# An attention, graph and LSTM kernel: the LSTM products of one-token sequences from fp32 to three fp32r passes

## The diff under test

The p = 1 products become three fp32r passes each. So h2 is kept as a high and a low part in place of one fp32 copy: ScalarE's relu now writes h2 back in place, and GpSimd makes both parts, in the LSTM's order, with two instructions per group. The weights of p = 1 are split by GpSimd in turn 5 of the first stage. The room in SBUF comes from x1's rows, which go to DRAM and are loaded again per unit, and from a single buffer for q.

```diff
--- before.py
+++ after.py
@@ -70,10 +70,10 @@
         gate_mm, gate_ready = sems2("gate_mm"), sems2("gate_ready")
-        h2_cols = sb("h2_cols", [D, n_cols])
-        x1_rows = sb("x1_rows", [D, n_cols])
+        x1_rows = nc.dram_tensor("x1_rows", (D, n_cols), F32).ap()
+        h2_parts = sb("h2_parts", [D, 2, n_cols], F32R)
         ident = sb("ident", [D, D])
-        w_in1 = sb("w_in1", [D, 4 * D])
+        w1_parts = sb("w1_parts", [D, 2, 4 * D], F32R)
         w_hi = sb("w_hi", [D, 3, 2, 4 * D], F32R)
         w_lo = sb("w_lo", [D, 3, 2, 4 * D], F32R)
@@ -93,7 +93,7 @@
             xt = s1("xt", [D, 2, GW])
-            q_sb = s1("q_sb", [D, 2, GW])
+            q_sb = s1("q_sb", [D, GW])
             v_sb = s1("v_sb", [D, 4, GW])
             sc = s1("sc", [D, 2, GW])
             pr = s1("pr", [D, 2, GB, GW])
@@ -139,7 +139,7 @@
             xt_in = [sem("xt_in0"), sem("xt_in1")]
             xr_in = [sem("xr_in0"), sem("xr_in1")]
             w_in = [sem("w_in0"), sem("w_in1s")]
-            w1_in = sem("w1_in")
+            w1_hi_done, w1_split = sem("w1_hi_done"), sem("w1_split")
             x1_kept = [sem("x1_kept0"), sem("x1_kept1")]
             setup_dve = sem("setup_dve")
             mask_ready = sem("mask_ready")
@@ -160,14 +160,15 @@
             rstd_ready, x1_ready = sem("rstd_ready"), sem("x1_ready")
             y1_mm, y1_ready, h1_mm, h1_added, h1_ready = (
                 sem("y1_mm"), sem("y1_ready"), sem("h1_mm"), sem("h1_added"), sem("h1_ready"))
-            y2_mm, y2_ready, h2_mm, h2_added, h2_ready = (
-                sem("y2_mm"), sem("y2_ready"), sem("h2_mm"), sem("h2_added"), sem("h2_ready"))
+            y2_mm, y2_ready, h2_mm, h2_added, h2_ready, h2_hi_ready, h2_lo_ready = (
+                sem("y2_mm"), sem("y2_ready"), sem("h2_mm"), sem("h2_added"), sem("h2_ready"), sem("h2_hi_ready"), sem("h2_lo_ready"))
             def holds(it, lag):
                 return not isinstance(it, int) or 0 <= it - lag < groups
             FIRST_SPLIT = 3
+            W1_TURN = 5
             def in_parts(it):
@@ -215,6 +216,9 @@
             def cols(g, width=GW):
                 return bass.ds(g * width, width)
+
+            def h2_place(part, g):
+                return h2_parts[:, part, cols(g)].rearrange("p (t b) -> p b t", b=GB)
             def phase1_sync(sp):
                 def body(it, j):
@@ -232,8 +236,6 @@
                             sp.dma_start(dst, src).then_inc(consts_in, 16)
                     if isinstance(it, int) and 1 <= it <= 3:
-                        if it == 3:
-                            sp.dma_start(w_in1[:], w_ih[:, 0]).then_inc(w1_in, 16)
                         for n in (2 * it - 2, 2 * it - 1):
                             need(sp, w_split, n - 1)
                             src = (w_ih if n % 2 == 0 else w_hh)[:, 1 + n // 2]
@@ -241,13 +243,15 @@
                     if holds(it, 2):
                         need(sp, res_ready, passed)
                         sp.dma_start(xr[:, j % 2], x_rows[:, bass.ds(at2, GW)]).then_inc(xr_in[j % 2], 16)
+                    if fixed and it == W1_TURN - 1:
+                        sp.wait_ge(w_split, 5)
+                        sp.dma_start(w_raw[:, 0], w_ih[:, 0]).then_inc(w_in[0], 16)
                 sp.dma_start(wq[:], w_qkv).then_inc(wq_in, 16)
                 iterations(sp, body)
                 body(groups + 1, (groups + 1) % UNROLL)
                 for s in x1_kept:
                     sp.wait_ge(s, 16 * (groups // 2))
-                sp.wait_ge(w1_in, 16)
             N_CONSTS = 9
@@ -281,7 +285,7 @@
                         of = slice(b * D, (b + 1) * D)
                         for h in range(HEADS):
                             rows = slice(HD * h, HD * h + HD)
-                            mm = nc.tensor.matmul(psum[:, h, of], q_sb[rows, m % 2, of], k_sb[m % 2][rows, of],
+                            mm = nc.tensor.matmul(psum[:, h, of], q_sb[rows, of], k_sb[m % 2][rows, of],
                                                   start=False, stop=(b == GB - 1))
                     mm.then_inc(score_mm, 1)
@@ -352,8 +356,10 @@
                 def lstm_product(c, k, gate):
-                    nc.tensor.matmul(psum[:, BANK[c][gate], :], w_in1[:, gate * D:(gate + 1) * D],
-                                     h2_cols[:, cols(UB // GB * c + k)], start=True, stop=True).then_inc(gate_mm[c], 1)
+                    for n, (w_part, x_part) in enumerate(((0, 0), (1, 0), (0, 1))):
+                        mm = nc.tensor.matmul(psum[:, BANK[c][gate], :], w1_parts[:, w_part, gate * D:(gate + 1) * D],
+                                              h2_parts[:, x_part, cols(UB // GB * c + k)], start=(n == 0), stop=(n == 2))
+                    mm.then_inc(gate_mm[c], 1)
                 def body(it, j):
                     def turn(use):
@@ -417,8 +423,8 @@
                     pe.wait_ge(h2_added, last - 3)
                     first_layer_y(*of(2), banks[4])
                     first_layer_h(*of(3), banks[6])
-                    pe.wait_ge(w1_in, 16)
-                    pe.wait_ge(h2_ready, 2 * (UB // GB))
+                    pe.wait_ge(w1_split, 1)
+                    pe.wait_ge(h2_lo_ready, 2 * (UB // GB))
                     lstm_product(0, 0, GATE_I)
                     pe.wait_ge(att_ready, last)
                     first_layer_h(*of(2), banks[5])
@@ -469,8 +475,8 @@
                 def copy_of_q(g, m, of):
                     act.wait_ge(q_mm, g + 1)
-                    need(act, score_mm, g - 1)
-                    nc.scalar.activation(q_sb[:, m % 2, :], of, ACT.Copy, scale=float(HD) ** -0.5).then_inc(q_ready, 1)
+                    need(act, score_mm, g)
+                    nc.scalar.activation(q_sb[:], of, ACT.Copy, scale=float(HD) ** -0.5).then_inc(q_ready, 1)
                 def copy_of_k(g, m, of):
                     act.wait_ge(k_mm, g + 1)
@@ -493,8 +499,7 @@
                 def relu_of_h2(g, m):
                     act.wait_ge(h2_added, g + 1)
-                    nc.scalar.activation(h2_cols[:, cols(g)].rearrange("p (t b) -> p b t", b=GB),
-                                         h2a[:, m % 2, :].rearrange("p (b t) -> p b t", b=GB), ACT.Relu).then_inc(h2_ready, 1)
+                    nc.scalar.activation(h2a[:, m % 2, :], h2a[:, m % 2, :], ACT.Relu).then_inc(h2_ready, 1)
                 def copy_of_ot(g, m, of):
                     act.wait_ge(pv_mm, g + 1)
@@ -693,7 +698,7 @@
                 def add_h2_bias(g, m, of):
                     dve.wait_ge(h2_mm, g + 1)
-                    need(dve, h2_ready, g - 1)
+                    need(dve, h2_lo_ready, g - 1)
                     nc.vector.tensor_tensor(h2a[:, m % 2, :].rearrange("p (b t) -> p b t", b=GB),
                                             of.rearrange("p (b t) -> p b t", b=GB),
                                             bias1[:].unsqueeze(1).to_broadcast([D, GB, D]),
@@ -825,18 +830,36 @@
                     nc.gpsimd.tensor_tensor(x_parts[:, 1, :], xt[:, m % 2, :], x_parts[:, 0, :].bitcast(F32),
                                             ALU.subtract).then_inc(x_split, 1)
+                def split_h2(g, m):
+
+                    h2 = h2a[:, m % 2, :].rearrange("p (b t) -> p b t", b=GB)
+                    pool.wait_ge(h2_ready, g + 1)
+                    nc.gpsimd.tensor_copy(h2_place(0, g), h2).then_inc(h2_hi_ready, 1)
+                    pool.wait_ge(h2_hi_ready, g + 1)
+                    nc.gpsimd.tensor_tensor(h2_place(1, g), h2, h2_place(0, g).bitcast(F32), ALU.subtract).then_inc(h2_lo_ready, 1)
+
                 def body(it, j):
                     if holds(it, 4):
                         norm(*lagged(it, j, 4))
+                    if isinstance(it, int) and it == W1_TURN:
+                        pool.wait_ge(w_in[0], 16 * 4)
+                        nc.gpsimd.tensor_copy(w1_parts[:, 0, :], w_raw[:, 0, :]).then_inc(w1_hi_done, 1)
+                        pool.wait_ge(w1_hi_done, 1)
+                        nc.gpsimd.tensor_tensor(w1_parts[:, 1, :], w_raw[:, 0, :], w1_parts[:, 0, :].bitcast(F32),
+                                                ALU.subtract).then_inc(w1_split, 1)
                     if not isinstance(it, int) or FIRST_SPLIT <= it + 1 < groups:
                         split_x(*lagged(it, j, -1))
                     if holds(it, 3):
                         residual(*lagged(it, j, 3))
+                    if holds(it, 6):
+                        split_h2(*lagged(it, j, 6))
                 pool.wait_ge(ones_ready, 1)
                 iterations(pool, body)
                 for g in range(groups - 3, groups):
                     norm(g, g % UNROLL)
+                for g in range(groups - 5, groups):
+                    split_h2(g, g % UNROLL)
         with ExitStack() as ctx:
@@ -859,12 +882,14 @@
             unit_neg_mean = s2("unit_neg_mean", [D, 2 * GB])
             unit_nmr = s2("unit_nmr", [D, 2 * GB])
             out_sb = s2("out_sb", [D, 2, GW])
```

(23 more changed lines are left out.)

## The program it belongs to

```python
# x: (64, 128, 128) = batch, node, feature; adj: (128, 128)
x = layernorm(x + attention(x, W, adj))            # 4 heads, masked by adj; its result is "x1"
h = relu(adj @ (x @ Wg0 + bg0))                    # per batch
h = relu(adj @ (h @ Wg1 + bg1))                    # "h2"
for p in 1, 2, 3, 4:                               # LSTM over windows of p tokens, weights of its own
    wins = h[:, :128 // p * p].reshape(-1, p, 128)
    last = lstm(Wih[p-1], Whh[p-1], bih[p-1], bhh[p-1], wins)   # gates: x_t @ Wih.T + h @ Whh.T + bias
    h[:, p-1::p] = last                            # replaces each window's last token
out = layernorm(x1 + h)
```

## The kernel as it stood

| | before |
|---|---|
| time, median of 3 | 509.74 us (509.14 to 509.75) |
| the profiled execution's own time | 510.42 us |
| its span | 508.5 us |
| TensorE (PE) busy | 458.2 us, 90% |
| its weight loads (PEld, overlap PE) | 381.4 us, 75% |
| VectorE (DVE) busy | 416.4 us, 82% |
| ScalarE (ACT) busy | 374.3 us, 74% |
| GpSimd (POOL) busy | 122.6 us, 24% |
| chain that ended last | PE 44%, DVE 22%, ACT 22%, issue 9%, POOL 1% |

### Profiler output for the unedited kernel

How to read it: one execution, slowest core, us unless ns; L and a number is a source line. 1 busy time by engine, 2 the same in 40 slices (tenths; PEclk the granted TensorE clock), 3 DMA queues, 4 the chain that set the end, 5 groups by cost and what they waited for, 6 DMA issues and landing times.

```text
span 508.5 us, 10858 instructions
## 1 busy us (share of the span) xinstructions
PE 458.2 (90%) x3629; PEld 381.4 (75%) x3644; DVE 416.4 (82%) x1015; ACT 374.3 (74%) x764; POOL 122.6 (24%) x171
## 2 busy tenths in 40 slices
PE   6788999999999979979989999899999899999881
PEld 3566788887878766657989588887779895889870
DVE  3889999999999987467777899777998577997675
ACT  1466788888888897766667867788766888666874
POOL 2755454444544322110000204000204002021004
PEclk9899999999999999999999999999999899999895
DMA  5502211121112110100000000002000010000022
GB/s 151 178 11 92 77 64 63 64 64 63 62 62 76 68 45 28 37 0 0 2 1 1 1 1 2 0 1 84 0 0 0 0 49 34 0 0 0 0 82 84
DMA packets 10834, 19.66 MB, mean 39 GB/s; under 512 B 1584, under 2 KB 2480, under 8 KB 10800
## 3 DMA queue, kind: packets, MB, share of 16 engines
q1 hardware_dynamic: 8496, 15.03, 8.9%
q10 hardware_dynamic: 2304, 4.20, 2.2%
HBM read 10.83 MB, written 4.19 MB: 30 GB/s over the span
## 4 chain that ended last, share of the span: by engine, by line
PE 44%; DVE 22%; ACT 22%; issue 9%; ACTq 1%; POOL 1%; DMA 1%; DVEq 0%; SPq 0%; POOLq 0%
PE psum L1011 12%; PE psum L1013 8%; ACT k_or_gates L918 8%; PE psum L284 3%; DVE sc L635 3%; ACT out_sb L1110 3%; PE psum L344 3%; PE psum L351 3%; DVE fc L939 3%; PE psum L302 3%; ACT pr L462 2%; DVE cell L942 2%; ACT tanh_c L925 2%; PE psum L278 2%; PE psum L328 2%
## 5 line engine op out<-in xcount | busy, mean ns | idle before, releaser
L918 ACT ACTIVATE k_or_gates<-psum,b_lstm 128x256 f32<-128x256 f32 (+2 forms) x312 | 151.9, 560 | 22.6 <-PE psum L1013 13.3
L1011 PE MATMUL psum<-h_split,w_hi 128*128 128x256 f32 (+2 forms) x576 | 142.3, 313 | 13.8 <-ACT k_or_gates L918 10.5
L1011 PEld LDWEIGHTS psum<-h_split,w_hi 128*128 128x128 f32 x576 | 101.2, 193 | 19.5 <-ACT k_or_gates L918 12.5
L1013 PE MATMUL psum<-h_step_split,w_hi 128*128 128x256 f32 (+2 forms) x384 | 93.5, 315 | 4.0 <-DVE h_step_split L969 3.7
L1011 PE MATMUL psum<-h_split,w_lo 128*128 128x256 f32 (+2 forms) x288 | 87.6, 310 | 0.0
L925 ACT ACTIVATE tanh_c<-cell 128x512 f32<-128x512 f32 (+2 forms) x88 | 45.2, 514 | 50.7 <-DVE cell L942 33.5
L1013 PEld LDWEIGHTS psum<-h_step_split,w_hi 128*128 128x128 f32 x384 | 65.7, 189 | 9.6 <-DVE h_step_split L969 4.9
L1013 PE MATMUL psum<-h_step_split,w_lo 128*128 128x256 f32 (+2 forms) x192 | 58.5, 311 | 0.0
L1011 PEld LDWEIGHTS psum<-h_split,w_lo 128*128 128x128 f32 x288 | 55.7, 193 | 1.5 <-issue 0.2
L462 ACT ACTIVATE pr<-sc 128x512 f32<-128x512 f32 x64 | 38.8, 640 | 18.4 <-DVE sc L635 18.4
L1232 POOL TENSOR_TENSOR h_split<-h_all,h_split 128x512 fp32r<-128x512 f32 x8 | 13.0, 1629 | 162.9 <-DVE h_split L961 162.9
(11 more groups left out here) (92 smaller groups left out, 843.3 us busy)
## 6 DMA issues: line engine op xcount, KB each, us to landing
xt<-x_cols SPq DMA_DIRECT2D x16, 256.0 KB, 2.9
xr<-x_rows SPq DMA_DIRECT2D x16, 256.0 KB, 2.7
x_rows<-x ACTq DMA_DIRECT2D x16, 256.0 KB, 3.2
out<-out_sb SPq DMA_DIRECT2D x6, 512.0 KB, 2.6
out<-out_sb SPq DMA_DIRECT2D x4, 256.0 KB, 2.0
w_raw<-w_ih SPq DMA_DIRECT2D x3, 256.0 KB, 3.4
w_raw<-w_hh SPq DMA_DIRECT2D x3, 256.0 KB, 3.8
w_in<-w_ih SPq DMA_DIRECT2D x1, 256.0 KB, 4.4
```

What stands on the lines that cost most here:

```text
L918: nc.scalar.activation(gates[c][:, gate, 0:n], psum[:, BANK[c][gate], 0:n], ACT.Tanh if gate == GATE_G else ACT.Sigmoid, bias=b_lstm[:, p ...
L1011: return nc.tensor.matmul(shaped(bank, slot)[:, batches], weights, h_view(h_split[c][:, x_part], slot)[:, batches], **flags)
L1013: return nc.tensor.matmul(bank, weights, h_step_split[c][:, x_part, 0:n], **flags)
```

## On the chip

The edit cost 0.90% of the run time.

The kernel after takes 513.91 us (median of 6, 513.05 to 514.38) beside 509.35 us before: a ratio of 1.0090, 95% interval 1.0075 to 1.0105. It is slower by 4.6 us, where 6 us less was forecast.

The account below looks back on a forecast made before the run. TensorE was taken to bound the LSTM turns: 4.5 us from three loop turns, 1 us from the first pair's products and 0.5 us from the relu sum to 6 us, giving 503.8 us, between 499.0 and 509.5.

Parts of the forecast that it names:

- the split's price of nothing: Attention stage: GpSimd's added split of h2, about 3.3 us a group, fits its 6.1 us idle time and costs nothing.
- The cost of a product: LSTM one-token products: fp32 0.86 us, three fp32r passes 0.68 us, so each product gives back 0.18 us.
- TensorE runs without a gap from the end of one turn into the next: LSTM turns: the chain of waits goes through TensorE alone during one-token products; 48 shorter products save 2.1 us per turn there.
- the 4.5 us counted for shorter products in the loop turns: Three LSTM loop turns: 1.5 us each of the 2.1 us of TensorE time saved reaches the end.
- The gain in the drain: Attention stage's drain and just behind: 1 us from the first pair's twelve products, about 0.5 us from h2's contiguous relu.
- The split is free in the steady groups: Attention stage: GpSimd idles 6.1 us per group and its output is wanted well after it is ready, so no cost.
- The price of the split itself: GpSimd's two scattered passes per group: about 3.3 us, taken from its scattered subtraction of 1629 ns.
- Nothing for the split in the drain: Attention stage's drain: the last splits are done some microseconds before the third slot asks for them, so no cost.
- The rival: Busier GpSimd disturbs VectorE or delivers its residual late, 1 us in some ten groups, about 514 us; slower given 0.18.

## Looking back

### Why the prediction was wrong

**The main cause of the loss is GpSimd's split of h2 at the end of the attention stage.** With that split left out, and the relu writing the high part itself, the kernel took 508.95 us instead of 513.91, the same as before the change (ratio 0.9994, 0.9979 to 1.0008). The step of the prediction that failed is the split's price of nothing, carried from the steady groups into the drain; it cost 4.9 us there. Two mechanisms share it:

- *A queue.* GpSimd took its operations in the order of the program. In the last turn the two passes of one group's split, from 187.42 to 190.19 us, stood ahead of the norm of group 13, whose moments came at 187.40 us. ScalarE's drain begins with the rows that this norm scales, and they started at 191.92 us instead of 189.78. With the norm put ahead of that one split they started at 189.59 us, and the kernel took 512.56 us, 1.7 us less.
- *A hold-up of VectorE.* In the drain four of VectorE's operations on SBUF started while a GpSimd operation ran and ended only after it: a cast of 0.43 us took 1.65 and 1.37 us, products of 0.69 us took 1.17 and 1.77 us, all on the chain to the end, 3.7 us together. With the last five groups' splits left out they took 0.43 and 0.69 us again, and the kernel took 509.90 us, 3.5 us less than with them. The Trainium skill ("SBUF — State Buffer", section "Who interferes with whom") says that VectorE's casts and its operations with two SBUF inputs can need a port that GpSimd shares, and that the second to start then waits for the first. The trace agrees: the bias add with one input in PSUM kept its 0.69 us. It agrees the other way round too: a GpSimd subtraction that started at 209.26 us, beside a VectorE product begun at 209.00, took 1.83 us where others took 1.53 to 1.56.

The queue struck a second time. The low part of the LSTM's first h, which GpSimd makes, stood behind the drain's five splits: its input was ready at 211.37 us and it ran from 222.64 to 224.36. TensorE, which needs it for the LSTM's third slot, stood idle for 2.07 us until then, and the granted clock showed 0.58, 0.50 and 0.64 from 222 to 234 us. This wait is not on the chain itself: the second half of that slot waited for VectorE's late high part until 227.4 us in any case. What it cost beside the hold-up of VectorE no run separates. With the idle stretches filled by matmuls into a bank that nothing reads, the clock stayed at 1.00 and the fourth slot's gates came 1.2 us earlier in the trace; in the time no more than 0.3 to 0.5 us of it appeared, less than the uncertainty.

Point by point:

- *The cost of a product* was right: three products fell from 2.57 to 2.06 us, 0.17 us for each, against 0.18 forecast.
- *"TensorE runs without a gap from the end of one turn into the next"* held for one loop turn of three, and the 4.5 us counted for shorter products in the loop turns were wrong. It was read from the first loop turn and taken for all three. There, 0.4 us came back (26.01 to 25.61 us from the first one-token product to the fourth slot's gates), and no more, because the chain then left TensorE for ScalarE and VectorE between 294.5 and 299.4 us; in the other two, nothing came back (26.82 to 26.88, 26.83 to 26.80). Before the change the chain of the second turn already ran from the first cell product to the third slot through VectorE and ScalarE, 11.45 us, and TensorE waited there for the high part of h. This was visible in the trace of the kernel before.
- *The gain in the drain*, forecast as 1 us of products and 0.5 us of relu: the relu did fall from 1.13 to 0.63 us. Of the products' 1 us, 0.45 us showed when the split was left out, from the normalized rows to the last bias add. In that run the next stretch then grew by 0.73 us at a clock of 0.78, and nothing was left.
- *The split is free in the steady groups* was right: a late relu of h1 in the steady turns came at 173.05 us instead of 173.22, with GpSimd 2.7 us busier per group.
- *The price of the split itself* was put at 3.3 us per group, from a subtraction of 1629 ns called scattered; measured were 2.7 us. That row did not show what it was taken for: the operation took 1.28 us the one time that no VectorE operation held it up (at 208.41 us) and 1.65 to 1.81 us the other seven times, each begun while VectorE made a product. So the trace before already had the mutual hold-up in it, on VectorE's side too: a product of 0.69 us took 0.99 us at 221.23 us, begun while GpSimd worked until 221.66.
- *Nothing for the split in the drain* was the step that turned the sign. For the steady turns the prediction set GpSimd's idle time against it and said that what it makes is wanted well after it is ready; for the drain it looked only at when the last splits are done, not at what stands behind them on GpSimd or runs beside them on VectorE. Before the change, in a steady turn, the norm ended 6.3 us ahead of the normalized rows; in the last turn these come right after the copies of the transposed probabilities, and the norm ended 0.5 us ahead of them. Likewise, GpSimd's idle time per group says nothing about the drain, where five splits meet a VectorE that is on the chain.
- *The rival*, a busier GpSimd that disturbs VectorE or delivers its residual late, named the right engine, but 1 us in each of some ten steady groups was the wrong place: there nothing was lost. That its 514 us is nearly the measured time is luck; the loss was 4.9 us in the one drain.

The passes as such are worth little here: with three passes and without the split the kernel ran at the old time, with or without the reload of x1. With fp32 products put back in the kernel after, it took 1.6 us longer, at the edge of what the intervals tell apart; the trace shows 0.4 us of it in the first loop turn and 0.6 us in the drain, and the same 227.9 us from the first loop turn to the end.

### What to carry to other kernels

Price work on a side engine in the fill and the drain too, not only in the steady turn: there the order of its work and the slack are different, and 2.8 us of "free" work stood ahead of a norm that the drain opened with. Before counting a shorter product, look at the chain of waits of every turn in which it stands; one turn out of three was bound by TensorE here, and shorter products won only 0.4 us in it before other engines took over. When work is given to GpSimd, check which VectorE operations on SBUF run beside it on the chain.

### What was not expected of the hardware

- VectorE's casts and two-input products on SBUF were not just slowed a little beside a GpSimd operation: those that started during it ended 0.27 to 0.55 us after it, a cast of 0.43 us up to 1.2 us late. A GpSimd subtraction that started during a VectorE product was held up in its turn, 1.83 us instead of 1.53 to 1.56.
- A scattered output (steps of 16 bytes) costs GpSimd too: its cast of 128x512 took 1.10 us scattered and 0.61 us in order, its subtraction, with one input scattered as well, 1.57 and 1.28 us (the scattered ones from the steady groups).
